# A residual stack on TensorE: the low half awaited inside the down tiles, the router's scalings on another engine, the last weights combined a step earlier

## What was changed

1. `down` waits for the high part before its first matmul and for the low part before the fifth; the order of the six matmuls is the same. In the very last down (turn 3 of step 27) the low matmul of the first output block comes before the high ones of the second, and counts `last_m0`.
2. The router: the two scalings of each of `router_1` and `router_2` go to ScalarE (`expert_shares`, `expert_weights`), with the sum of the two shares as the accumulator's output, between the input splits of batch element 0 (before: in step 0). What is left on VectorE (`r_inverse`, `pass_weights`) goes there too.
3. `combine(26)` and `combine(27)` write to a buffer of their own in `l3_ug0`, and run one step sooner.
4. Around the crossing: `low_t(3, B11)` goes from VectorE to GpSimd; GpSimd's T3 sum and low parts are put between the weights of step 26; ScalarE's `high_t` are spread; on VectorE `low_t(3, T2)` goes ahead of `add_c22(51)` and `gate(25, 1)`, and `gate(25, 2)` goes behind `add_c12(51)` in the next step.
5. In step 0: `m_high(1)` on ScalarE goes ahead of the copies of B22 and T4 and of `nonlinear(0, 0)`; `high_s(1, 0)` goes behind `copy_u2(1)`.
6. The end: no down of step 27 before `m3(55)`; downs (26, 2) and (26, 3) move one place back; then the downs of step 27 in the turns 0, 2, 1, 3. `take(3, 0)` waits for two of them, `take(3, 1)` for `last_m0` and for all four. `low_h(27, 1)` goes behind `gate(27, 3)`.

```diff
+LAST_ORDER = (0, 2, 1, 3)
+LOW_TURN_LAST = (0, 2, 1, 3)
...
+        s_last = l3_ug0.rearrange("p a k c -> p (a k c)").rearrange("p (n a i c) -> p n a i c", n=2, a=2, i=4)
+        def s_buf(n):
+            return s_last[:, n - FIRST[3], :, :, :] if n >= FIRST[3] else s_f[:, :, :, :]
...
# GpSimd
             def combine(n):
-                if n:
+                if 0 < n < FIRST[3]:
                     pool.wait_ge(sc_lo, 2 * n)
...
             def weights(n):
-                combine(n)
+                if n < FIRST[3]:
+                    combine(n)
+                if FIRST[3] <= n + 1 < NSB:
+                    combine(n + 1)
+                if n == FIRST[3]:
+                    for i in (B11, B21):
+                        low_t(3, i)
                 low_a1(n, 0)
                 low_a22(n)
                 low_a1(n, 1)
+                if n == FIRST[3]:
+                    pool.wait_ge(*x_ready(3, 1, 1))
+                    nc.gpsimd.tensor_tensor(t_f(T3 - T1), x_block(1, 1, 1), x_block(1, 0, 1), ALU.subtract
+                                            ).then_inc(t_ok[T3], 1)
                 if n:
                     low_dn(n - 1)
                 low_s(n, 0)
+                if n == FIRST[3]:
+                    for i in (B22, T1):
+                        low_t(3, i)
                 if n:
                     low_s(n, 1)
+                if n == FIRST[3]:
+                    low_t(3, T4)
...
# ScalarE
+            def expert_shares():
+                act.wait_ge(r_inv_ok, 1)
+                for b in range(B):
+                    nc.scalar.activation(top_p[:, b, :], top_e[:, b, 0:2], ACT.Copy, scale=r_inv[:, b:b + 1],
+                                         accum_out=r_sum[:, b:b + 1]).then_inc(r_p, 1)
+            def expert_weights():
+                act.wait_ge(r_inv_ok, 2)
+                for b in range(B):
+                    nc.scalar.activation(w_raw[:, b, :], top_p[:, b, :], ACT.Copy, scale=r_inv[:, b:b + 1]
+                                         ).then_inc(r_raw, 1)
             xt_high(0, 0)
+            expert_shares()
             m_high(0)
             xt_high(0, 1)
+            expert_weights()
...
             seed(0)
-            for i in (T3, B22):
-                high_t(0, i)
+            high_t(0, T3)
+            m_high(1)
...
                     copy_u2(0)
-                    high_t(0, T4)
+                    for i in (B22, T4):
+                        high_t(0, i)
                     nonlinear(0, 0)
-                    m_high(1)
...
                     high_a1(n + 1, 1)
+                if n == FIRST[3] - 1:
+                    high_t(3, B22)
                 nonlinear(n, 2)
-                if n + 1 < NSB:
+                if 0 < n < NSB - 1:
                     high_s(n + 1, 0)
                 high_dn(n)
                 copy_u2(2 * n + 1)
+                if n == 0:
+                    high_s(1, 0)
                 nonlinear(n, 3)
                 high_h(n, 0)
+                if n == FIRST[3] - 1:
+                    high_t(3, T2)
                 copy_u3(2 * n + 1)
                 if n + 1 < NSB:
                     high_s(n + 1, 1)
-                if n == FIRST[3] - 1:
-                    high_t(3, T2)
                 if n + 1 < NSB:
                     seed(2 * n + 2)
+                if n == FIRST[3] - 1:
+                    for i in (T1, T3):
+                        high_t(3, i)
                 high_h(n, 1)
...
                 if n == FIRST[3] - 1:
-                    for i in (T3, T1, T4, B22):
-                        high_t(3, i)
+                    high_t(3, T4)
...
# TensorE
             def down(n, i):
...
-                pe.wait_ge(hlo_ok, 4 * n + i + 1)
-                for m in range(KD):
+                def high_part(m):
                     for w in (dn_lo, dn_hi):
                         nc.tensor.matmul(acc[2 * m + c][:, :], w[...], h_hi[:, t, :], ...)
-                for m in range(KD):
-                    mm = nc.tensor.matmul(acc[2 * m + c][:, :], dn_hi[...], h_lo[:, t, :], ...)
-                mm.then_inc(down_mm, 1)
+                def low_part(m):
+                    if m == 0:
+                        pe.wait_ge(hlo_ok, 4 * n + (LOW_TURN_LAST[i] if n == NSB - 1 else i) + 1)
+                    return nc.tensor.matmul(acc[2 * m + c][:, :], dn_hi[...], h_lo[:, t, :], ...)
+                pe.wait_ge(hhi_ok, 4 * n + i + 1)
+                high_part(0)
+                if n == NSB - 1 and i == 3:
+                    low_part(0).then_inc(last_m0, 1)
+                    high_part(1)
+                else:
+                    high_part(1)
+                    low_part(0)
+                low_part(1).then_inc(down_mm, 1)
...
-                    down(n - 1, 2 * a + 1)
+                    down(n - 1, 2 if n == NSB - 1 and a == 1 else 2 * a + 1)
                     m7(j)
                     m5(j)
                     if j + 1 < 2 * NSB:
                         m1(j + 1)
-                    if a == 0:
+                    if n == NSB - 1:
+                        if a == 1:
+                            down(n - 1, 3)
+                    elif a == 0:
                         down(n - 1, 2)
                     else:
                         down(n, 0)
                     m4(j)
                     m3(j)
-            for i in range(1, 4):
+            for i in LAST_ORDER:
                 down(NSB - 1, i)
...
# VectorE
+            def r_inverse(turn):
+                dve.wait_ge(*((r_exp, B) if turn == 1 else (r_p, B)))
+                nc.vector.reciprocal(r_inv[:, :], r_sum[:, :]).then_inc(r_inv_ok, 1)
+            def pass_weights():
+                nc.vector.memset(w_pass[:, :, 0:1], 1.0).then_inc(r_w, 1)
+                dve.wait_ge(r_raw, B)
+                nc.vector.tensor_scalar(w_part[:, :, :], w_raw[:, :, :], 1.0 - MOE_SCALE, None, ALU.mult).then_inc(r_w, 1)
+                dve.wait_ge(r_w, 2)
+                nc.vector.scalar_tensor_tensor(out=w_pass[:, :, 1:PASSES], in0=w_raw[...], scalar=MOE_SCALE,
+                                               in1=w_part[...], op0=ALU.mult, op1=ALU.add).then_inc(r_w, 1)
             w0_add(1)
+            r_inverse(1)
...
             xt_low(0, 0)
+            r_inverse(2)
             m_low(0)
             xt_low(0, 1)
+            pass_weights()
             w1_mask(1)
...
             def take(group, c):
-                dve.wait_ge(down_mm, 4 * LAST[group] + 3 + c)
+                if group < 3:
+                    dve.wait_ge(down_mm, 4 * LAST[group] + 3 + c)
+                elif c == 0:
+                    dve.wait_ge(down_mm, 4 * LAST[group] + 2)
                 for m in range(KD):
+                    if group == 3 and c == 1:
+                        dve.wait_ge(down_mm if m else last_m0, 4 * (LAST[group] + 1) if m else 1)
...
                     b_add(1)
-                    router_1()
                     m_low(1)
                     add_c22(0)
                     xt_low(1, 0)
                     xt_low(1, 1)
-                    router_2()
-                    dve.wait_ge(r_w, 3 + B)
+                    dve.wait_ge(r_w, 3)
                 else:
                     add_c12(2 * n - 1)
+                    if n == FIRST[3]:
+                        gate(n - 1, 2)
                     gate(n - 1, 3)
...
                         combine_t(3, i)
-                    low_t(3, B11)
...
                 low_h(n, 0)
+                if n == FIRST[3] - 1:
+                    low_t(3, T2)
                 add_c22(2 * n + 1)
                 gate(n, 1)
...
-                if n == FIRST[3] - 1:
-                    low_t(3, T2)
...
-                low_h(n, 1)
+                if n < NSB - 1:
+                    low_h(n, 1)
...
-                if n < NSB - 1:
-                    gate(n, 2)
                 if n == FIRST[3] - 1:
                     low_t(3, T3)
+                elif n < NSB - 1:
+                    gate(n, 2)
             add_c12(2 * NSB - 1)
+            low_h(NSB - 1, 2)
             gate(NSB - 1, 3)
-            low_h(NSB - 1, 2)
+            low_h(NSB - 1, 1)
             low_h(NSB - 1, 3)
```

More of the change, by code:

```diff
@@ L192, in cond_residual_stack @@
         out_ok = [sem(f"out_ok{n}") for n in range(2)]
+        last_m0 = sem("last_m0")
         stored = sem("stored")
@@ L473, in _ @@
             for n in range(NSB):
-                if n == FIRST[3]:
-                    low_t(3, T4)
-                    low_t(3, B22)
                 if n + 1 < NSB:
                     weights(n + 1)
-                if n == FIRST[3] - 1:
-                    pool.wait_ge(*x_ready(3, 1, 1))
-                    nc.gpsimd.tensor_tensor(t_f(T3 - T1), x_block(1, 1, 1), x_block(1, 0, 1), ALU.subtract
-                                            ).then_inc(t_ok[T3], 1)
                 if n == NSB - 1:
                     low_dn(n)
-                if n == FIRST[3] - 1:
-                    low_t(3, B21)
-                    low_t(3, T1)
         @block.scalar
```

(8 more changed lines are left out.)

39 lines of the change are left out of this document (9 added, 30 removed).

## The program it belongs to

```
x = x + (x @ W_base.T + b_base + lora(x, cond_8))           # L0
x = x + (x @ (sum_g cond_8[g] * weight[g] * mask).T + bias)  # L1
x = x + moe(x)       # L2: top-2 of 8 experts by softmax(cond_8), and one shared expert
x = x + l3(x)        # L3: expert argmax(cond_8)

def mlp(x, g, u, d):  return (gelu(x @ g) * (x @ u)) @ d      # 256 -> 1024 -> 256
# moe(x) = mlp(shared) + w1 * mlp(expert 1) + w2 * mlp(expert 2)
#   w = top-2 of softmax(cond_8), divided by their sum
# l3(x) = (silu(x @ wu + bu) * (x @ wg + bg)) @ wd + bd       # 256 -> 512 -> 256
```

## Where the time went without the edit

| | |
|---|---|
| median of three runs | 467.53 us (467.51 to 469.27) |
| the profiled execution | 468.56 us |
| its span, first to last instruction | 466.5 us |
| TensorE busy (matmul) | 455.7 us, 98% |
| TensorE weight loads | 374.6 us, 80% |
| VectorE, ScalarE, GpSimd busy | 365.8, 328.5, 309.0 us |
| mean granted TensorE clock | 0.998 |

### Its profile

One profiled execution on the slowest core, in us unless ns is written; L12 is line 12 of the kernel. 1 busy time (PEld: TensorE's weight loads), 2 busy tenths in 40 slices (PEclk: granted clock), 3 DMA queues, 4 the chain that ended last, 5 costly groups with the idle time before them and its releaser, 6 DMA issues.

```text
span 466.5 us, 6369 instructions
## 1 busy us (share of the span) xinstructions
PE 455.7 (98%) x2036; PEld 374.6 (80%) x2036; DVE 365.8 (78%) x464; ACT 328.5 (70%) x621; POOL 309.0 (66%) x306
## 2 busy tenths in 40 slices
PE   7989999999999999999999999999999999998995
PEld 6878888888888888888888888888888888776874
DVE  5798577888887677667868887876768787999876
ACT  6667766787777766677667877787667767887652
POOL 4978466766786666756776776766776666769710
PEclk9999999999999999999999999999999999999999
DMA  8910040364401654013040040310400000000043
GB/s 260 383 57 1 0 137 0 98 116 58 136 1 58 144 70 136 0 23 115 1 130 6 1 135 1 90 47 1 135 1 0 1 2 0 1 1 0 1 74 107
DMA packets 58977, 29.52 MB, mean 63 GB/s; under 512 B 40385, under 2 KB 53313, under 8 KB 58945
## 3 DMA queue, kind: packets, MB, share of 16 engines
q1 hardware_dynamic: 56320, 28.47, 22.0%
q10 hardware_dynamic: 2624, 0.66, 0.6%
HBM read 27.02 MB, written 2.10 MB: 62 GB/s over the span
## 4 chain that ended last, share of the span: by engine, by line
PE 90%; DVE 6%; issue 2%; DMA 1%; SPq 0%; ACT 0%; DVEq 0%
PE bank L866 21%; PE bank L807 18%; PE bank L809 18%; PE bank L813 18%; PE bank L869 10%; PE bank L763 2%; DVE g_f L1128 1%; DMA l_nat<-in_L_cond_weight_dram 1%; DVE bank L968 1%; DVE t_lo L1086 1%; DVE h_lo L1135 1%; DVE top_p L998 0%; PE bank L879 0%; PE bank L718 0%; PE bank L737 0%
## 5 line engine op out<-in xcount | busy, mean ns | idle before, releaser
L807 PE MATMUL bank<-t_hi,gu_hi 128*128 128x512 f32 x392 | 153.1, 391 | 1.3 <-DVE m_lo L1038 1.3
L813 PE MATMUL bank<-t_lo,gu_hi 128*128 128x512 f32 x392 | 152.8, 390 | 0.2 <-POOL t_lo L455 0.2
L809 PE MATMUL bank<-t_hi,gu_lo 128*128 128x512 f32 x392 | 152.6, 389 | 0.0
L1135 DVE TENSOR_TENSOR h_lo<-g_f,h_hi 128x512 fp32r<-128x512 f32 x112 | 113.9, 1017 | 36.0 <-ACT h_hi L603 35.9
L603 ACT ACTIVATE h_hi<-g_f 128x512 fp32r<-128x512 f32 x112 | 70.4, 630 | 46.1 <-DVE g_f L1123 35.2
L866 PE MATMUL bank<-h_hi,dn_lo 128*128 128x512 f32 x224 | 87.9, 392 | 2.4 <-DVE h_lo L1135 2.4
L445 POOL TENSOR_TENSOR gu_lo<-s_f,gu_hi 128x512 fp32r<-128x512 f32 x56 | 73.8, 1318 | 23.4 <-ACT gu_hi L558 23.4
L807 PEld LDWEIGHTS bank<-t_hi,gu_hi 128*128 128x128 f32 x392 | 73.6, 188 | 17.4 <-DVE m_lo L1038 1.7
L866 PE MATMUL bank<-h_hi,dn_hi 128*128 128x512 f32 x224 | 87.3, 390 | 0.0
L813 PEld LDWEIGHTS bank<-t_lo,gu_hi 128*128 128x128 f32 x392 | 73.6, 188 | 16.2 <-POOL t_lo L455 0.6
L809 PEld LDWEIGHTS bank<-t_hi,gu_lo 128*128 128x128 f32 x392 | 73.6, 188 | 15.0
(11 more groups left out here) (119 smaller groups left out, 602.2 us busy)
## 6 DMA issues: line engine op xcount, KB each, us to landing
raw_gu<-n_L_cond_skill_gate_dram SPq DMA_DIRECT2D x8, 512.0 KB, 4.0
raw_gu<-in_L_cond_skill_up_dram SPq DMA_DIRECT2D x8, 512.0 KB, 5.5
raw_dn<-n_L_cond_skill_down_dram SPq DMA_DIRECT2D x8, 512.0 KB, 6.3
l_nat<-in_L_cond_weight_dram SPq DMA_DIRECT2D x8, 256.0 KB, 4.6
x_nat<-in_x_dram SPq DMA_DIRECT2D x4, 512.0 KB, 6.2
raw_dn<-_L_cond_shared_down_dram SPq DMA_DIRECT2D x4, 512.0 KB, 7.2
raw_gu<-_L_cond_shared_gate_dram SPq DMA_DIRECT2D x3, 512.0 KB, 4.4
raw_gu<-in_L_cond_shared_up_dram SPq DMA_DIRECT2D x3, 512.0 KB, 5.4
```

The lines of the kernel that those rows point to most:

```text
L807: nc.tensor.matmul(bank[:, :], gu_hi[:, n % 2, a, w, :], t_hi[b][:, t, :], start=start, stop=False, skip_group_check=True)
L809: nc.tensor.matmul(bank[:, :], gu_lo[:, n % 2, a, w, :], t_hi[b][:, t, :], start=False, stop=False, skip_group_check=True)
L813: nc.tensor.matmul(bank[:, :], gu_hi[:, n % 2, a, w, :], t_lo[b][:, t, :], start=False, stop=True, skip_group_check=True).then_inc(made, 1)
L1135: nc.vector.tensor_tensor(h_lo[:, t, :], g_f[:, t, :], h_hi[:, t, :].bitcast(F32), ALU.subtract).then_inc(hlo_ok, 1)
```

## Expected

TensorE was taken as the bound, with 455.7 us of matmuls in a span of 466.5. Head 1.3, step 24 0.3, crossing 0.9 and end 2.1 sum to 4.6 us: from the median 467.53 to 462.9, range 460.8 to 465.9.

## On the chip

The kernel now needs 0.88% less time.

The changed kernel takes 464.13 us, the median of four runs (463.76 to 464.24); before, timed beside it, 468.00 (four runs, 467.51 to 469.27). The ratio is 0.9912 [0.9896, 0.9928]: faster by 3.4 to 4.9 us. The forecast was 462.9 in a range of 460.8 to 465.9. A later control, six runs of the same kernel, gave 463.82 and 0.9905 [0.9888, 0.9922]. The profiled execution took 464.24, with a span of 462.4 against 466.5: 4.1 less, where the sum said 4.6.

A forecast was written before the change was run, and what follows sets the result against it.

The forecast's parts named there:

- The head: Step 0: `m1(1)` no longer waits for VectorE's `m_low(1)`, `low_s(0,1)` just fits; 1.3 us won, bounds 0.8 and 1.56.
- the cover by `low_t(0,B11)`: Head, VectorE: delay from tiny router operations, taken as 0.6 us, ends in `low_t(0,B11)`, which absorbs up to about 0.8.
- The wait: In 112 downs: one more wait costs 0 each (bounds 0 and 0.11 us); the old one moves four matmuls back.
- Rival 3: Downs: the middle wait holds back the fifth weight load; at 0.11 us a down the time is 475; chance 0.04.
- Rival 4: Downs and end: the high part is late, so the wait's move saves nothing, VectorE's end stays late; 465.8; chance 0.05.
- Step 24: At 396.71, where ScalarE's table load delays a hidden part: the moved wait wins back 0.28 us.
- The crossing: Crossing to group 3: 2.2 us lost of the old 3.1, a gain of 0.9; bounds -1.0 and 3.1.
- The turns of 1.72: Crossing: VectorE's operations with two SBUF inputs and GpSimd's take turns; one pair costs 1.72 us.
- Rival 1: Crossing is clean: T4 and `low_h(25,0)` slip between GpSimd's operations, 2.7 us come back, not 0.9; 461.1; chance 0.18.
- rival 2: Crossing: low T2 ahead of `add_c22(51)` makes `m3(51)` 2 us late, not 0.7; 464.8, up to 466; chance 0.25.
- The end: Last downs without stalls, 1.69 us won; last copy at 460.5 instead of 462.68; 2.1 taken, bounds 1.4 and 2.3.
- the stores behind it are unchanged: End of the kernel: the stores behind the last copy stay as before, so the 2.1 us gain is kept.

The follow-up runs named there:

- the run of the router: The kernel before with only the router on ScalarE and the new order of step 0: 467.04 us, 0.9978 of before.

## Afterwards

### Why the prediction was right, and where not

**The head.** 1.3 was taken, and 1.4 measured at an equal start: the late one is next `low_s(0,1)`, done at 35.0 where 34.4 was worked out, and `m6(1)` lost 0.14. At an equal start that is 34.6 (the control and the run of the router). The router's shares on ScalarE and the cover by `low_t(0,B11)` came as written. What was missed lies outside the change: a transfer at the start of the head, 0.47 us later in this profile, took a third of it.

**The wait.** Its cost of 0 held, and was shown by itself (336 more waits: +0.1 us, and the same 348.4 us for 1537 matmuls). Rival 3 is out with it. Rival 4, a late high part in place of the low one, is out too: the waits at the downs of rows 2 went with the split and came back when it was undone. Step 24 gave 0.28 as predicted. But the forecast booked only those 0.3 under it. Undone in the changed kernel it costs 1.9 us, and 1.6 were counted in the trace when it was put in alone: it is also what made the terms of the crossing and the end come out. Those terms were right as sums, since the working put the low half at the fifth matmul in both; as a statement of which edit earns what, the list misleads.

**The crossing.** 0.9 taken, 1.01 measured; 2.2 to be lost, 2.07 lost, at the four places named: 0.3, 0.7, 0.5 and 0.4, with 0.3 of restarts; with theirs they measure 0.22, 0.79, 0.50 and 0.47. The turns of 1.72 (measured 1.70 from start to start) carried it. Rival 1 (clean) and rival 2 (a start of `m3(51)` 2 us late) did not come; rival 2's wait did, at 0.68. The new order by itself is worth 0.3 to 0.6.

**The end.** 2.1 taken, 2.1 measured up to the last copy (1.69 lost before and nothing now; 0.41 between the last down and the last copy). The step that failed is "the stores behind it are unchanged": they take 0.3 more, because they are now the bound.

**The sum.** 1.4 - 0.47 + 0.28 + 1.01 + 2.1 - 0.3 = 4.0, and the span fell by 4.1. Of the 1.2 us between 462.9 and 464.13, 0.5 are the base (467.53 was the median shown, 468.00 the one beside the result), and 0.7 the sum (4.6 against 3.9), which is about the late landing and the stores. The control, whose landing was on time, is 4.5 under the median beside it (468.36). With before spread over 2 us, the base is the least certain number here. Profile against profile, 464.0 was forecast and 464.24 came.

**What stays open.** The spread of before's 2 us went with parts 2 and 5. Which wait of the old head made it isn't shown, since each kernel left one trace. It wasn't tried whether the late landing at 7.72 us can be avoided, nor were parts 2 and 5 run apart. Whether an order exists that loses less than 1.3 in the crossing is open too: five were tried.

### What to carry to other kernels

Put a wait at the instruction that needs the operand: in the middle of a product a satisfied wait cost nothing, and a late operand is covered by the matmuls ahead of it. Where two engines take turns, work a crossing out turn by turn before reordering it: taking away the wait that shows moved the loss to the next link, and only taking turns out of the chain's way shortened it, up to what the postponed work cost. And undo a part within the finished change as well as trying it alone; here the two agreed, and the part that looked smallest in the sum was the largest.

### What the runs showed of the hardware

- A wait already satisfied cost TensorE nothing ahead of the first, third, fifth and sixth matmul of a down, five in six matmuls: 1458 matmuls in 330 us with and without the three added, 463.93 us against 463.82.
- A subtraction of 128 x 512 with two SBUF inputs takes VectorE 0.68 alone and 1.78 when it falls in behind GpSimd's; GpSimd's takes 1.30 alone and 1.74 behind VectorE's. In alternation the pair takes 1.70. Even an operation of four elements a partition (L1057) took 0.63 in the changed kernel's trace and 0.17 in the control's, where its neighbour (L1055) took the 0.63. One that reads PSUM stayed at 0.68 beside GpSimd.
- Four stores of 262 KB close behind one another fill the DMA engines (382 GB/s for 2.5 us); the kernel's end then hangs on when the first store can start, and no longer on the last copy alone (4.13 us from the last copy's start to the end in ten traces, 3.80 in the four in which the copies stand further apart).
